# A network layer kernel on one core: first transfers split by partitions, and orders made anew

**Profile.** How to read it: one execution, slowest core, us unless ns; L and a number is a source line. 1 busy time by engine, 2 the same in 40 slices (tenths; PEclk the granted TensorE clock), 3 DMA queues, 4 the chain that set the end, 5 groups by cost and what they waited for, 6 DMA issues and landing times.

```text
span 54.0 us, 1025 instructions
## 1 busy us (share of the span) xinstructions
PE 49.3 (91%) x328; PEld 27.7 (51%) x328; DVE 45.3 (84%) x81; ACT 33.3 (62%) x71; POOL 34.9 (65%) x46
## 2 busy tenths in 40 slices
PE   4998599999999999999799999999999999999800
PEld 2273568688864635731346253134831652899600
DVE  0059099999999999989999999989998999899910
ACT  0093094039843989976499799999954998040000
POOL 1004082929959999977999980999999998000000
PEclk9999999999999999999999999999999999999999
DMA  0699999400000000000000000000000050000293
GB/s 0 171 274 278 348 371 355 162 0 0 0 0 0 6 0 12 0 0 0 0 0 0 0 6 0 0 18 0 0 0 0 0 194 0 0 0 0 87 375 122
DMA packets 3173, 3.75 MB, mean 69 GB/s; under 512 B 352, under 2 KB 2144, under 8 KB 3168
## 3 DMA queue, kind: packets, MB, share of 16 engines
q1 hardware_dynamic: 2448, 2.97, 16.7%
q10 hardware_dynamic: 720, 0.72, 3.9%
HBM read 2.64 MB, written 1.05 MB: 68 GB/s over the span
## 4 chain that ended last, share of the span: by engine, by line
PE 63%; POOL 15%; DMA 8%; DVE 4%; issue 3%; SPq 2%; DVEq 0%; POOLq 0%
PE sum_ps L827 16%; PE z_ps L740 16%; POOL pairs L290 11%; DMA wl_sb<-blocks_in 8%; PE lin_ps L740 8%; PE lin_ps L780 7%; PE z_ps L808 7%; PE z_ps L812 3%; DVE y L623 2%; POOL low L279 2%; PE lin_ps L833 2%; PE z_ps L805 2%; DVE y L631 2%; POOL uT L267 2%; PE z_ps L735 1%
## 5 line engine op out<-in xcount | busy, mean ns | idle before, releaser
L290 POOL TENSOR_TENSOR pairs<-aT 128x512 f32<-128x512 f32 (+1 forms) x32 | 25.4, 834 | 1.0 <-ACT aT L376 1.0
L388 ACT ACTIVATE h<-z_ps 128x512 f32<-128x512 f32 x39 | 20.5, 608 | 4.2 <-PE sum_ps L827 1.8
L827 PE MATMUL sum_ps<-h,gather_sb 128*32 128x512 f32 x96 | 12.2, 601 | 0.0
L566 DVE TENSOR_REDUCE pair_sum<-pairs 128x32 f32<-128x1024 f32 x8 | 9.7, 1218 | 0.0
L574 DVE TENSOR_REDUCE pair_sum<-pairs 128x32 f32<-128x1024 f32 x8 | 9.7, 1213 | 0.0
L261 POOL TENSOR_TENSOR xq<-x_sb,qe 128x256 f32<-128x256 f32 (+1 forms) x5 | 3.9, 790 | 6.9 <-ACT qe L358 5.5
L740 PE MATMUL z_ps<-zT,wl_sb 128*128 128x256 f32 x24 | 5.9, 387 | 0.8 <-DMA wl_sb<-blocks_in 0.8
L604 DVE TENSOR_SCALAR h<-z_ps 128x512 f32<-128x512 f32 x9 | 6.0, 688 | 0.5 <-PE z_ps L812 0.2
L808 PEld LDWEIGHTS z_ps<-high,pick_r 32*128 32x128 f32 x44 | 2.2, 181 | 7.5 <-ACT h L388 4.9
L808 PE MATMUL z_ps<-high,pick_r 32*128 32x512 f32 x44 | 5.6, 495 | 0.3 <-POOL low L279 0.3
L780 PE MATMUL lin_ps<-wl_sb,uT 128*128 128x256 f32 x24 | 5.9, 388 | 0.0
(11 more groups left out here) (58 smaller groups left out, 57.0 us busy)
## 6 DMA issues: line engine op xcount, KB each, us to landing
wl_sb<-blocks_in SPq DMA_DIRECT2D x2, 256.0 KB, 4.6
x_sb<-blocks_in SPq DMA_DIRECT2D x2, 256.0 KB, 4.9
outT<-y SPq DMA_DIRECT2D x2, 256.0 KB, 2.0
x_sb<-blocks_in SPq DMA_DIRECT2D x2, 128.0 KB, 3.5
x_sb<-blocks_in ACTq DMA_DIRECT2D x2, 128.0 KB, 3.6
pick_sb<-blocks_in SPq DMA_DIRECT2D x1, 256.0 KB, 5.1
outT<-y SPq DMA_DIRECT2D x2, 128.0 KB, 2.1
outT<-y ACTq DMA_DIRECT2D x1, 256.0 KB, 2.4
```

The costliest lines, as they stand in the source:

```text
L290: nc.gpsimd.tensor_tensor(pairs[:, n // 2 % SLOTS, n % 2, twos, at.start:, :], rows[:, at].rearrange("p (m e) -> p m e", e=2).unsqueeze(2) ...
L388: nc.scalar.activation(h[:, k % RING * STRIPS + s, :], z_at(k, s)[:, :], ACT.Relu).then_inc(s_h_act, 1)
L566: nc.vector.tensor_reduce(sums_of(n, slice(0, HALF)).rearrange("p u (m e) -> p u m e", e=2), pairs[:, n % SLOTS, :, 0:HALF // 2, :, :].rea ...
L827: mm = nc.tensor.matmul(sum_ps[s * N:(s + 1) * N, :], gather_sb[:, c, :], h[:, k % RING * STRIPS + s, :], start=(c == 0), stop=(c == CHUNK ...
```

**Starting point.**

| what | value |
|---|---|
| median of three runs | 55.6 us (55.48 to 55.86) |
| profiled execution, its own time | 55.78 us |
| its span in the trace | 54.0 us |
| TensorE (PE) busy | 49.3 us, 91% |
| VectorE (DVE) busy | 45.3 us, 84% |
| GpSimd (POOL) busy | 34.9 us, 65% |
| ScalarE (ACT) busy | 33.3 us, 62% |
| share of the chain that ended last | PE 63%, POOL 15%, DMA 8%, DVE 4% |
| granted clock of TensorE, of full speed | 1.00 |

**Reference program.**

```python
def layer0(v, q, W3, b3, W2, b2):
    q_emb = relu(q @ W3 + b3)
    v_sum = sum(v, axis=1, keepdims=True)
    x = (n * v + v_sum) * q_emb[:, None, :]          # n = 32
    return relu(x @ W2 + b2)

def layer1(v, q, W1, b1, W2, b2, W3, b3):
    qe = relu(q @ W3 + b3)
    pairs = (v[:, :, None, :] + v[:, None, :, :]) * qe[:, None, None, :]
    h = relu(einsum('nijd,de->nije', pairs, W1) + b1)
    x = sum(h, axis=2)
    return relu(x @ W2 + b2)

x = x + layer0(x, cond, ...)
x = x + layer1(x, cond, ...)
```

**Change tried.** The first four arrays are no longer cut by feature halves but by partitions: SyncE's queue brings partitions 0 to 63, ScalarE's 64 to 127, each with both feature halves in one row (2,048 bytes for x and the weights where it was 1,024). A consumer of either half now waits for both queues. In addition the order of calls is changed on all four engines and for TensorE, and the list `ON_VECTOR`, which says which of the cuts VectorE takes in place of ScalarE, has seven entries where it had nine:

```diff
-ON_VECTOR = [(), (1,), (), (0, 2), (), (1,), (2,), (1, 3), (1,), (), (1,), ()]
+ON_VECTOR = [(), (0,), (), (1, 2), (0,), (), (0,), (1,), (1,), (), (), ()]
```

The diff, cut to its core (left out are the same kind of moves in the middle of the lists of VectorE, ScalarE and GpSimd, and in the helpers the replacement of `x_in` by `wait_inputs`):

```diff
@@ -163,9 +163,11 @@
         def half(buf, g, k):
             return buf[:, g, k * GR:(k + 1) * GR]
 
-        def x_in(g, k):
-
-            return s_xb_in[g] if g < 2 and k == 1 else s_x[g]
+        def wait_inputs(engine, g):
+
+            engine.wait_ge(s_x[g], 16)
+            if g < 2:
+                engine.wait_ge(s_xb_in[g], 16)
 
         def by_half(ap):
             return ap.rearrange("p (k r) -> p k r", k=KD)
@@ -229,10 +231,11 @@
             def inputs(g):
                 sp.dma_start(x_sb[:, g, :], block_of[f"x{g}"]).then_inc(s_x[g], 16)
 
-            sp.dma_start(q_sb[:, 0:Q_HALF], block_of["q0"]).then_inc(s_q[0], 16)
-            sp.dma_start(half(x_sb, 0, 0), block_of["x00"]).then_inc(s_x[0], 16)
-            sp.dma_start(wl_sb[:, 0, 0, :], block_of["w00"]).then_inc(s_wl[0], 16)
-            sp.dma_start(half(x_sb, 1, 0), block_of["x10"]).then_inc(s_x[1], 16)
+            sp.dma_start(q_sb[0:HP, 0:Q0], block_of["q0"][0:HP]).then_inc(s_q[0], 16)
+            sp.dma_start(x_sb[0:HP, 0, :], block_of["x0"][0:HP]).then_inc(s_x[0], 16)
+            sp.dma_start(wl_sb[0:HP, 0, :, :],
+                         block_of["w0"][0:HP].rearrange("p (k e) -> p k e", k=KD)).then_inc(s_wl[0], 16)
+            sp.dma_start(x_sb[0:HP, 1, :], block_of["x1"][0:HP]).then_inc(s_x[1], 16)
             sp.dma_start(q_sb[:, Q0:], block_of["q2"]).then_inc(s_q[2], 16)
             weight(1)
             inputs(2)
...
@@ -301,21 +304,21 @@
             gated(0, 1)
             gated(1, 0)
             gated(1, 1)
+            gated(2)
             gated(3)
-            gated(2)
             pair_wide(0)
             pair_wide(1)
             pair_rest(0)
             pair_rest(1)
+            pair_wide(2)
             low_part(1)
-            pair_wide(2)
             pair_wide(3)
             pair_rest(2)
             pair_rest(3)
             pair_wide(4)
             pair_wide(5)
+            gated1(3)
             pair_rest(4)
-            gated1(3)
             low_part(2)
             pair_rest(5)
             pair_wide(6)
...
@@ -361,7 +365,8 @@
             def shifted(g, k):
                 if g == OWN:
                     act.wait_ge(s_q[0], 16)
-                act.wait_ge(x_in(g, k), 16)
+                    act.wait_ge(s_q[1], 16)
+                wait_inputs(act, g)
                 nc.scalar.activation(half(xb, g, k), half(x_sb, g, k), ACT.Identity,
                                      bias=q_sb[:, AT_B2 + k:AT_B2 + k + 1]).then_inc(s_xb[g], 1)
 
@@ -409,26 +414,26 @@
 
             first()
             gates(0)
+            shifted(0, 0)
             shifted(1, 0)
-            shifted(0, 0)
+            shifted(0, 1)
             shifted(1, 1)
             gates(1)
-            shifted(0, 1)
             own_rows(0)
+            pick_parts()
+            shifted(3, 0)
             shifted(2, 0)
-            shifted(3, 0)
-            shifted(3, 1)
             own_rows(1)
-            pick_parts()
             shifted(2, 1)
             high_part(1)
+            shifted1(1, 0)
+            shifted(3, 1)
             cut(0, 0)
             cut(0, 1)
             cut(0, 2)
             cut(0, 3)
-            shifted1(0, 0)
-            cut(1, 0)
-            shifted1(1, 0)
+            cut(1, 1)
+            shifted1(2, 0)
             cut(1, 2)
             cut(1, 3)
             cut(2, 0)
@@ -436,44 +441,46 @@
...
             cut(9, 0)
             cut(9, 1)
             cut(9, 2)
             cut(9, 3)
             cut(10, 0)
+            cut(10, 1)
+            turned(2)
             cut(10, 2)
             cut(10, 3)
             cut(11, 0)
             cut(11, 1)
             cut(11, 2)
             cut(11, 3)
-            turned(2)
+            turned_end(0)
+            shifted1(3, 1)
             shifted1(0, 1)
-            turned_end(0)
             turned_end(1)
             own_out()
 
...
@@ -642,14 +650,14 @@
                 nc.vector.tensor_scalar(twice_b3[:, :], q_sb[:, AT_B3 + KD:AT_B3 + 2 * KD], 2.0, None,
                                         ALU.mult).then_inc(s_cols, 1)
 
+            summed_half(0, 0)
+            summed_half(0, 1)
+            first_mixed()
+            gated_sum(0, 1)
+            first_gated()
             columns()
-            summed_half(0, 0)
-            first_mixed()
-            first_gated()
-            summed_half(0, 1)
+            mixed(0, 1)
             summed_half(1, 0)
-            gated_sum(0, 1)
-            mixed(0, 1)
             summed_half(1, 1)
             gated_sum(1, 0)
             gated_sum(1, 1)
@@ -672,52 +680,50 @@
...
+            with_self(2)
             add_up_upper(4)
+            layer1(1, 0)
+            layer1(1, 1)
             add_up_lower(5)
-            with_self(2)
-            layer1(1, 0)
             add_up_upper(5)
-            cut(10, 1)
-            layer1(1, 1)
             add_up_lower(6)
             add_up_upper(6)
             add_up_lower(7)
+            add_up_upper(7)
             with_self_end(0)
+            own_sum()
             with_self_end(1)
-            add_up_upper(7)
-            own_sum()
             layer1(2, 0)
-            layer1_end(0)
             layer1(2, 1)
             layer1(OWN, 0)
             layer1(OWN, 1)
+            layer1_end(0)
             layer1_end(1)
 
         @block.tensor
@@ -731,7 +737,11 @@
                 q_wide = q_sb[:, 0:BATCHES].unsqueeze(1).to_broadcast([Q, P // BATCHES, BATCHES])
                 for k in range(KD):
                     at = AT_W3 + layer * D + k * P
-                    pe.wait_ge(s_q[KD if layer else k], 16)
+                    if layer:
+                        pe.wait_ge(s_q[KD], 16)
+                    else:
+                        pe.wait_ge(s_q[0], 16)
+                        pe.wait_ge(s_q[1], 16)
                     nc.tensor.matmul(gates_ps(layer, k), q_sb[:, at:at + P], q_wide, start=True,
                                      stop=True).then_inc(s_qe_ps, 1)
 
@@ -753,7 +763,8 @@
...
                 if g == 0:
-                    pe.wait_ge(s_wl0b if k else s_wl[0], 16)
+                    pe.wait_ge(s_wl[0], 16)
+                    pe.wait_ge(s_wl0b, 16)
                 if (g, k) == (1, 0):
...
@@ -907,34 +918,34 @@
             sum_pairs(2)
             pair_sums(4)
             sum_pairs(3)
+            pair_sums(5)
             lin1_half(3, 0)
             lin1_half(3, 1)
-            pair_sums(5)
+            pair_sums(6)
             sum_pairs(4)
-            pair_sums(6)
-            turns(1)
             sum_pairs(5)
             pair_sums(7)
+            turns(1)
             sum_pairs(6)
             pair_sums(8)
             sum_pairs(7)
             pair_sums(9)
             lin2_half(1, 0)
             lin2_half(1, 1)
+            sum_pairs(8)
             pair_sums(10)
-            sum_pairs(8)
+            turns(2)
             sum_pairs(9)
             pair_sums(11)
-            turns(2)
-            lin2_own(0)
+            lin2_half(2, 0)
+            lin2_half(2, 1)
             sum_pairs(10)
             sum_pairs(11)
-            lin2_half(2, 0)
+            lin2_own(0)
             turns_end(0)
+            lin2_own(1)
             turns_end(1)
-            lin2_half(2, 1)
             lin2_end(0)
-            lin2_own(1)
             lin2_end(1)
 
 
@@ -980,10 +991,9 @@
               for w in (L1_cond_W1, L1_cond_W2))
 
     blocks = {
-        "q0": queries[:, 0:Q_HALF], "q1": queries[:, Q_HALF:Q0],
-        "x00": xT[0, 0], "x01": xT[0, 1],
-        "w00": np.asarray(L0_cond_W2)[0:P], "w01": np.asarray(L0_cond_W2)[P:],
-        "x10": xT[1, 0], "x11": xT[1, 1],
+        "q0": queries[:, 0:Q0], "x0": xT[0].transpose(1, 0, 2).reshape(P, W),
+        "w0": np.asarray(L0_cond_W2).reshape(KD, P, D).transpose(1, 0, 2).reshape(P, KD * D),
+        "x1": xT[1].transpose(1, 0, 2).reshape(P, W),
         "q2": queries[:, Q0:], "w1": w1,
         "x2": xT[2].transpose(1, 0, 2).reshape(P, W), "x3": xT[3].transpose(1, 0, 2).reshape(P, W),
         "b1": np.asarray(L1_cond_b1).reshape(1, D),
```

More of the change, by code:

```diff
@@ L12 @@
 P = 128
+HP = P // 2
 BATCHES, N, D, Q = 32, 32, 256, 128
@@ L39 @@
 AT_W3 = AT_B1 + KD
-Q_HALF = AT_W3 + P
 Q0 = AT_W3 + D
 Q_COLS = Q0 + D
-ON_VECTOR = [(), (1,), (), (0, 2), (), (1,), (2,), (1, 3), (1,), (), (1,), ()]
+ON_VECTOR = [(), (0,), (), (1, 2), (0,), (), (0,), (1,), (1,), (), (), ()]
 def on_scalar(k, s):
@@ L258, in gated @@
                 at = slice(0, KD) if k is None else slice(k, k + 1)
-                pool.wait_ge(x_in(g, k), 16)
+                wait_inputs(pool, g)
                 pool.wait_ge(s_qe, KD)
@@ L327, in _ @@
             pair_rest(8)
+            pair_rest(9)
             low_part(3)
-            pair_rest(9)
             pair_wide(10)
@@ L333, in _ @@
             pair_rest(11)
-            own_sum(0)
```

(55 more changed lines are left out.)

**Outcome.** The kernel now needs 1.7% more time.

The changed kernel takes 56.36 us (median of 6 runs, 55.91 to 56.98) against 55.54 us of the kernel before (6 runs, 55.19 to 55.86). The ratio is 1.0172, 95% interval 1.0111 to 1.0234: it is slower by 1.1 to 2.3%. The prediction was 54.9 us with a range of 54.1 to 55.8.

What follows compares the result with a forecast made beforehand. TensorE was taken to bound the kernel. About 0.45 us at the start, 0.25 us of the middle gap and next to nothing in the tail made 0.7 us off 55.6: 54.9 us, range 54.1 to 55.8.

Steps and rivals of the forecast that it cites:

- longer rows would bring the first weights about 0.8 us earlier: At the start: 2,048-byte rows from the beginning bring layer 0's first weights about 0.8 us earlier, near 5.2 us.
- the rise from 275 to about 350 GB/s: Input transfers: about 275 GB/s while rows are 1,024 bytes or shorter, 348 to 371 with 2,048-byte rows.
- The 0.45 us booked for the start: TensorE's first product of layer 0 starts 0.4 to 0.5 us before its old 5.97 us; about 0.45 us gained.
- the predicted 5.5: At the start: layer 0's first product is ready near 5.5 us, and TensorE starts there.
- one more VectorE step of 0.46 us: At the start: VectorE sums both halves of x before it mixes, one more 0.46 us step (3.67 to 4.14).
- the second half of group 0 no longer stands behind the sum of group 1: At the start: VectorE's second-group sum no longer precedes the gated half TensorE needs next, protecting the 0.4 to 0.5 us gain.
- The 0.25 us of the middle: Middle gap of 0.27 us before products awaiting GpSimd's low part: GpSimd fills its waits with pair work, saving 0.25 us.
- The tail: After 46 us: next to nothing gained; it stays a chain of TensorE work and the last store.
- The way to the other side: Late x, TensorE starting at or after 6 us, tail's group 2 product awaiting ScalarE's copy: 55.9 us; slower by over 1%: 0.14.

**Why the prediction was wrong.**

**The main cause of the outcome** is the form of the first transfers. With the new transfers alone, in the old orders, the kernel took 56.83 us, a ratio of 1.0238 to the kernel before; with the new orders alone it took 55.15 us, 0.9947. Within the transfers the larger part seems to be their 64 rows: with the wait for both queues and two more issues on each, but the old 128 rows, the ratio was only 1.0091 (1.006 to 1.0123), so about 1.5 of the 2.4% are left for the 64-row transfers themselves. Even and odd partitions in place of halves, again 64 rows each, cost 2.1%. Their data land late. In the three traces with 64 rows (the changed kernel, the transfers alone, even and odd partitions) both parts of the first x were there at 4.59 to 4.68 us, with 128 rows and the wait for both at 4.10 and 4.13 us. The second x arrived at 7.62 and 7.75 us with 64 rows in the old orders, with 128 rows in column halves at 6.53 to 6.99; the changed kernel's profiled execution, 55.99 us long, had 7.03. There TensorE's last wait at the start was for layer 1's gate weights, until 7.86 us. In the kernel with both waits and added issues over 128-row transfers it had them at 7.29 us, though they were issued 0.3 us later.

**The step that failed: longer rows would bring the first weights about 0.8 us earlier, at 5.2 us.** They landed at about 6.3 us (issued on ScalarE's queue at 2.22, reported 4.1 us later), and TensorE's first product began at 6.41 us in place of 5.97. The prediction took the rise from 275 to about 350 GB/s in the page's slices as the effect of row length. The slices don't show that: with only the orders new, the old transfers moved 339 GB/s at 4 to 5 us, where in the kernel before they moved 247. Whole arrays in rows of 2,048 bytes over 128 partitions did move 347 to 370 GB/s at 3 to 5 us, but the weights still landed at 6.07 us. That kernel was 2.0% slower: the queries came 0.67 us later, and in its trace TensorE's seven warm-up matmuls behind them (on a constant, ahead of the real work) took 2.23 us in place of 1.26 and held back the first product. And the change gave the longer rows only by halving their number; the rate was then lower, 268 GB/s at 4.5 to 7.5 us against 349.

**The step behind it failed too: a gain at the first product was taken for a gain of the kernel.** The 0.45 us booked for the start hold only if TensorE doesn't wait again. With the new orders over the old transfers the first product did begin early, at 5.65 us, near the predicted 5.5, and TensorE then stood 0.68 us for layer 1's gate weights and reached the own rows of layer 1 at 10.56 us, against 10.50 before. The prediction named the waits for the first weights and for x, and not this one.

**A term that was left out: the issue itself.** The prediction looked at bytes and not at queues. Each 64-row issue took 0.55 to 0.84 us against 0.38 to 0.46 with 128 rows, so ScalarE's table load, which stands behind four of them, went from 2.63 to 3.53 us and the gates from 4.03 to 4.93, and layer 1's gate weights were issued at 3.24 us in place of 2.59. Four small transfers more in the old kernel, which put off the same load as far, cost 0.9%.

**x was taken to land as before, with one more VectorE step of 0.46 us.** The first sum began 0.98 us later, at 4.65. The wait for both parts alone, with the old transfers, cost 0.8%, and its first sum began at 4.13: about half of that shift comes with the wait, the rest with the transfers. The second sum itself cost less than the 0.46 us allowed for it: from the first sum to the mixing it is 0.67 us now (4.65 to 5.32) and was 0.47 (3.67 to 4.14), so 0.20 us.

**That the second half of group 0 no longer stands behind the sum of group 1 was right**, and worth about 0.5 us in the traces with the new transfers: TensorE reached the own rows at 11.49 us in the old orders and at 11.00 in the new, though x of group 1 also landed 0.59 us apart in the two (7.62 and 7.03). But it could protect a gain only where there was one; here it halved a loss, and over the old transfers it gave nothing at the own rows (10.56 us against 10.50).

**The 0.25 us of the middle, which GpSimd was to save by filling its waits with pair work, did not come.** The gap of 0.27 us before TensorE's products on the low part stands in both traces. GpSimd was not late with other work there: it waited 1.28 us for ScalarE's high part (0.62 us before), which waits for VectorE in turn:

```profile
25.05 1.28 POOL L282 TENSOR_TENSOR low<-a,high 128x512 fp32r<-128x512 f32 x1 [1.28 <-ACT high L386]
```

**The tail was taken as next to nothing**, and here the traces show what the new orders gained, 0.5% by themselves, since TensorE reached the own rows no earlier with them. Over the old transfers the 256 KB store of group 0 leaves 1.43 us ahead of VectorE's end, not 0.55, and the span ends 2.2 us behind VectorE in place of 2.5.

**The way to the other side** was named in the prediction by half: late x, TensorE at or after 6 us, a wait for ScalarE's copy in the tail, 55.9 us. Its first two steps are what happened. The third isn't in the trace, where TensorE works without a gap from 43.76 us to its end at 51.70. Longer issues and the lower rate, which it didn't hold, are what the runs show besides.

The Trainium skill bears on this at two places. "DMA: Bandwidth & Descriptors", in its rules for kernel authors, advises against two transfers to disjoint partition halves and for one over 128 partitions, as both share the same engines. The runs agree with the first advice, with a loss of 2.4% against feature halves over 128 partitions. The second did not help here: one transfer over 128 partitions for each array was 2.0% slower than those. "SBUF — State Buffer", in its part on the DMA port swizzle, says that partitions 0 to 63 reach only 8 of 16 ports. Taken for each transfer by itself, that rule would make even and odd partitions faster than halves; they were not (1.0214 against 1.0238, intervals overlapping), so for two halves in flight together no run here shows a price of the ports.

What stays open: the share of 1.5 points is a difference of two ratios whose intervals just touch, and the added issues copy the longer ones only roughly (they put off the weights by 0.45 us, not x of the first group). Three of the changed kernel's six executions took 56.68 us or more, and none of them was traced. The same transfers landed up to 0.7 us apart from one trace to the next (the first weights at 6.06 us in the kernel before and at 5.36 with only the orders new), so a single landing proves little by itself. It is open, too, why the engines stand idle for a tenth or more of the time with 64 rows, and how much TensorE's slower pace at the start takes in each kernel. No run changed the number of rows at a fixed length of row without also changing how many bytes a transfer has.

**What to carry to other kernels.**

A rate read from slices of a profile belongs to everything in flight there, not to one property of the rows; ask which array is needed first and when that one lands, and count the issue time on each queue with what the issuing engine has to do behind it. Before a wait's end is booked as a gain, look for the next wait of the same engine: here it ate all of it. Cutting a transfer into column halves over all 128 partitions, each with a wait of its own, beat both fewer, longer rows and whole arrays here. Where a change bundles a layout with a new order, time each alone: one may hide what the other costs.

**What the runs showed of the hardware that was not expected.**

- The issue of a transfer with 64 rows is longer than that of one with 128, and the same in each of the three kernels that have it: 0.54 to 0.58 us for the queries, 0.84 us for x of group 0 on ScalarE's queue, 0.57 to 0.63 us for the rest, against 0.37 to 0.46 us. The 128-row transfer right behind them on SyncE's queue took 0.59 us as well, where it took 0.43.
- Putting off an issue by 0.48 us did not put off the landing: with the added issues the weights issued at 2.14 us on ScalarE's queue were reported 3.8 us later, those issued at 1.66 us in the kernel before 4.4 us later, both near 6 us.
- The same seven warm-up matmuls on TensorE took 1.21 to 2.23 us in these traces. Five of 512 columns ahead of them took 2.29 us, near the pace of 1.2 GHz (512 columns in 0.43 us), while the granted clock of the rows says 1.00. The slower pace reached real work in two kernels: the first product's four passes took 1.68 us with whole transfers and 1.49 us with the added issues, where the others took 1.08 to 1.13.
